# The first pair as plain products of halves instead of seven-product ones, in a sequence layer and feed-forward kernel on eight cores

### What is the reference?

```python
x = layernorm(x)                      # 1024 features
xn = x * rsqrt(mean(x*x) + eps) * norm_w
u = (xn @ in_w.T + in_b) * sigmoid(xn @ gate_w.T + gate_b)   # 1024 -> 2048
b, c, d = (u @ w.T + bias for w in (b_w, c_w, d_w))          # 2048 -> 2048
h[t] = a * h[t-1] + b[t]
y = (c * h + d) @ out_w.T + out_b                            # 2048 -> 1024
x = x0 + layernorm(x0) + y            # the two residual additions
z = layernorm(x)
x = x + (silu(z @ wg.T) * (z @ wu.T)) @ wd.T                 # 1024 -> 3072 -> 1024
```

### Which lines change?

(In the diff, the first `plain_a` and `plain_o` are TensorE's, the last `plain_o` is GpSimd's, and the changed waits and loads above it are those of `raw`.) In the first pair, stages A, BC and O form every output quadrant as a plain sum of products of halves. Each output goes to the next of seven PSUM banks, and ScalarE and VectorE read it from there straight away. The sums of the moving operand for U, CH and the first pair's xn fall away. `assemble` forms only S1 and S3 for plain units, to be saved for later pairs; the fold no longer forms them for out, and GpSimd reads out's raw blocks back from memory. The order of the raw loads changes: a21 comes last, once the buffer's previous unit is used up. The gating products, which GpSimd did, go to VectorE.

```diff
+        def plain_out(o, first, last, pairs):
+            at_ = out_at[o]
+            if first and at_ >= 7:
+                plain_read(t, *outs[at_ - 7])
+            for n, (w, x) in enumerate(pairs):
+                y = mm(pb[at_ % 7][:], w, x, first and n == 0, last and n == len(pairs) - 1)
+            if last:
+                y.then_inc(p_pl, 1)
+
+        def halves(u, r, c, src, n_k, m=None):
+            res = []
+            for kh in range(2):
+                w = STG[:, u % 2] if (r, kh) == (1, 0) else blk(u, (0, 1, None, 6)[2 * r + kh])
+                w = w if m is None else w[:, 512 * m:512 * (m + 1)]
+                res += [(w[:, 128 * k:128 * (k + 1)], src[:, k, ((0, 3), (1, 5))[kh][c]])
+                        for k in range(n_k)]
+            return res
+
+        def plain_a(u0):
+            for q, r, c in A_ORDER:
+                if (r, c) == (0, 0):
+                    weights(u0 + q, 0)
+                if q == 0 and r == 0:
+                    t.wait_ge(v_xs, 8 * (c + 1))
+                for m in range(2):
+                    plain_out(("A", q, r, c, m), True, True, halves(u0 + q, r, c, XN, 4, m))
...
+        def plain_o(u0):
+            for i in range(4):
+                for w in range(2):
+                    weights(u0 + 2 * i + w, 0)
+                for w in (0, 1) if i == 0 else (None,):
+                    for r, c in RC:
+                        if w == 1 and r == 0:
+                            plain_read(t, "BC", 15, 1, c, 1)
+                        pairs = []
+                        if w != 1:
+                            pairs += halves(u0 + 2 * i, r, c, U, 8)
+                        if w != 0:
+                            pairs += halves(u0 + 2 * i + 1, r, c, CH, 8)
+                        plain_out(("O", i, r, c, 1), w != 1, w != 0, pairs)
...
             tt(blk(u, 3), a21, blk(u, 6), ALU.add).then_inc(v_asm, 1)
+            if d["plain"]:
+                tt(blk(u, 4), blk(u, 0), a21, ALU.subtract).then_inc(v_asm, 4)
+                return
...
-            if n == 1 and f >= 4:
-                v.wait_ge(v_xs, 8 * n + f + 1)
-                moving_w(XN, f - 4, v_xn)
...
-                tt(o[:, 3], a21, o[:, 0], ALU.add).then_inc(v_ods, 1)
-                tt(o[:, 4], o[:, 1], a21, ALU.subtract).then_inc(v_ods, 1)
...
-                tt(f_o[:, 3], a21, a22, ALU.add).then_inc(v_os, 1)
-                tt(f_o[:, 4], a11, a21, ALU.subtract).then_inc(v_os, 1)
...
             if u >= 2:
-                g_.wait_ge(p_pos[2], o["last"] + 1)
+                if o["plain"]:
+                    g_.wait_ge(p_pl, o["half"])
...
-            g_.dma_start(RG[:, u % 2, 1:3, 0:sz], src[:, 0:2]).then_inc(m_raw[u % 2], 16)
-            g_.dma_start(STG[:, u % 2, 0:sz], src[:, 2]).then_inc(m_raw[u % 2], 16)
-            g_.dma_start(blk(u, 6), src[:, 3]).then_inc(m_raw[u % 2], 16)
+            g_.dma_start(RG[:, u % 2, 1:3, 0:sz], a11_12).then_inc(m_raw[u % 2], 16)
+            g_.dma_start(blk(u, 6), a22).then_inc(m_raw[u % 2], 16)
+            if o and o["plain"]:
+                g_.wait_ge(p_pl, o["done"])
+            g_.dma_start(STG[:, u % 2, 0:sz], a21).then_inc(m_raw[u % 2], 16)
...
+        def plain_o(u0):
+            g_.wait_ge(v_sub, 32)
...
+            for i in range(3):
+                raw(u0 + 2 * i + 2)
+                raw(u0 + 2 * i + 3)
```

More of the change, by code:

```diff
@@ L190, in build_nc, with plain_read, plain_done @@
     g_zs = sem("g_zs")
+    RC = [(r, c) for r in range(2) for c in range(2)]
+    A_ORDER = ([(q, r, c) for c in range(2) for q in range(2) for r in range(2)]
+               + [(q, r, c) for q in range(2, 8) for r, c in RC])
+    outs = ([("A", q, r, c, m) for q, r, c in A_ORDER for m in range(2)]
+            + [("BC", i, r, c, i % 2) for i in range(16) for r, c in RC]
+            + [("O", i, r, c, 1) for i in range(4) for r, c in RC])
+    out_at = {o: t for t, o in enumerate(outs)}
+    n_by = {"a": 0, "v": 0}
+    read_by = []
+    for o in outs:
+        e = "v" if o[4] else "a"
+        n_by[e] += 1
+        read_by.append((e, n_by[e]))
+    def plain_read(e, *o):
+        k, n = read_by[out_at[o]]
+        e.wait_ge(a_pl if k == "a" else v_pl, n)
+    def plain_done(e, *o):
+        e.wait_ge(p_pl, out_at[o] + 1)
     phases = []
@@ L211, in build_nc @@
         per = 2 if st in ("A", "FGU") else 1
-        for i in range(4 if st == "O" else n_u * per * len(ps)):
+        plain = ps[0] == 0 and st in ("A", "BC", "O")
+        for i in range(0 if plain else 4 if st == "O" else n_u * per * len(ps)):
             mqs.append((st, n_of[st]))
@@ L215, in build_nc @@
         for i in range(n_u):
-            asm = st != "O" and ps[0] == 0
+            asm = ps[0] == 0
+            ts = [t for t, o in enumerate(outs) if o[:2] == (st, i // 2 if st == "O" else i)]
+            half = 1 + max(t for t in ts if outs[t][2] == 0) if plain else 0
+            done = 1 + max(ts) if plain else 0
             idx = {"FGU": 6 * h + i, "FD": 4 * h + i}.get(st, i)
@@ L219, in build_nc @@
             z = 5 - units[-2]["z"] if asm and len(units) >= 2 else 0
-            units.append(dict(st=st, idx=idx, last=last, z=z, asm=asm,
+            units.append(dict(st=st, idx=idx, last=last, z=z, asm=asm, plain=plain, half=half, done=done,
                               n_asm=n_asm, n_re=n_re,
@@ L276, in consumed @@
         d = units[u]
+        if d["plain"]:
+            e.wait_ge(p_pl, d["done"] if sub else d["half"])
+            return
         e.wait_ge(p_pos[6 if sub else 3], d["last"] + 1)
@@ L379, in stage_two, with plain_bc @@
                             ln1_pe(*ln1_slot(ph, step), pos)
+        def plain_out(o, first, last, pairs):
[22 more added lines that the diff above has]
+                    plain_out(("A", q, r, c, m), True, True, halves(u0 + q, r, c, XN, 4, m))
+        def plain_bc(ph, u0):
+            for i in range(16):
+                weights(u0 + i, 0)
+                for j, (r, c) in enumerate(RC):
+                    if i == 0 and r == 0:
+                        plain_read(t, "A", 7, 1, c, 1)
+                    plain_out(("BC", i, r, c, i % 2), True, True, halves(u0 + i, r, c, U, 8))
+                    for pos in ((0, 1), (2, 3), (4, 5), (6,))[j]:
+                        ln1_pe(*ln1_slot(ph, i), pos)
+        def plain_o(u0):
[12 more added lines that the diff above has]
+                        plain_out(("O", i, r, c, 1), w != 1, w != 0, pairs)
         def stage_bc(ph, p, m0, u0):
@@ L560, in pe_program @@
         for ph, (st, ps, h, m0, u0) in enumerate(phases):
-            if st in ("A", "FGU"):
+            if st == "A" and ps[0] == 0:
+                plain_a(u0)
+            elif st == "BC" and ps[0] == 0:
+                plain_bc(ph, u0)
+            elif st == "O" and ps[0] == 0:
+                plain_o(u0)
+            elif st in ("A", "FGU"):
                 stage_two(ph, st, ps, h, m0, u0)
@@ L577, in scratch @@
         p = ps[0]
-        if st == "A":
-            g = 8 * p + 8
+        if p == 0 and st == "A" and tile not in (6, 7, 9):
+            plain_read(e, "A", 7, 1, 1, 1)
+        elif p == 0 and st == "BC" and tile not in (7, 9):
+            plain_read(e, "BC", 15, 1, 1, 1)
+        elif p == 0 and st == "O" and tile in (1, 3, 4):
+            plain_read(e, "O", 3, 1, 1, 1)
+        elif st == "A":
+            g = 8 * p
             if tile in (6, 7, 9):
@@ L809, in dve_program, with plain_a @@
                    4: ((10, 11), (12, 13)), 5: ((14, 15), ())}
+        UPOS = ((0, 3), (1, 5))
+        def plain_a(u0):
+            for n, (q, r, c) in enumerate(A_ORDER):
+                plain_done(v, "A", q, r, c, 1)
+                plain_read(v, "A", q, r, c, 0)
+                if q == 4 and (r, c) == (0, 0):
+                    v.wait_ge(m_ods[1], 256)
+                v.scalar_tensor_tensor(U[:, q, UPOS[r][c]], pb[out_at["A", q, r, c, 1] % 7][:],
+                                       s_bias[:, 8 * r + q:8 * r + q + 1], S[:, n % 6],
+                                       ALU.add, ALU.mult).then_inc(v_pl, 1)
+                if (q, r, c) == (1, 1, 0) or q >= 1 and (r, c) == (1, 1):
+                    assemble(u0 + q + c)
@@ new lines, in plain_bc @@
+        def plain_bc(u0):
+            for i in range(16):
+                q, m = i // 2, i % 2
+                n, r_ = 2 + i // 8, i % 8
+                if r_ == 3:
+                    ln1_mean(n)
+                    ln1_var(n)
+                for j, (r, c) in enumerate(RC):
+                    tile = PB[q % 2][2 * r + c]
+                    if m == 0:
+                        plain_read(v, "BC", i, r, c, 0)
+                        row = slice(8 * r + q, 8 * r + q + 1)
+                        if c == 0:
+                            if i == 0 and r == 0:
+                                v.wait_ge(v_ones, 2)
+                                v.wait_ge(a_oc, 1)
+                            init = s_h[:, row]
+                        else:
```

(137 more changed lines are left out.)

207 lines of the change are left out of this document (115 added, 92 removed).

### What does the profiler show before the change?

How to read it: one execution, slowest core, us unless ns; L and a number is a source line. 1 busy time by engine, 2 the same in 40 slices (tenths; PEclk the granted TensorE clock), 3 DMA queues, 4 the chain that set the end, 5 groups by cost and what they waited for, 6 DMA issues and landing times.

```text
span 2864.0 us, 42980 instructions; the slowest of 8 cores (2833.2 to 2864.0 us)
## 1 busy us (share of the span) xinstructions
PE 2622.3 (92%) x11747; PEld 1167.3 (41%) x11984; DVE 1877.4 (66%) x2654; ACT 908.2 (32%) x1487; POOL 938.3 (33%) x783
## 2 busy tenths in 40 slices
PE   5869989899999987988988999999999999899999
PEld 2324434344444432433433444444444444344444
DVE  0458697756778569645783568785667856853553
ACT  2235313125211132522541442312521114332441
POOL 3004363413211234345563323341321123433334
PEclk9979999999999998999998999999999999999999
DMA  9958989653344575488659545465343355349118
GB/s 159 199 201 194 214 205 226 205 170 110 125 129 129 197 174 152 130 233 208 162 131 272 166 133 151 155 183 177 107 128 129 123 189 164 119 131 252 56 58 252
DMA packets 216311, 472.67 MB, mean 165 GB/s; under 512 B 19984, under 2 KB 56848, under 8 KB 215568
## 3 DMA queue, kind: packets, MB, share of 16 engines
q1 hardware_dynamic: 185248, 413.27, 45.5%
q0 software_dynamic: 30832, 56.63, 12.9%
HBM read 391.71 MB, written 134.74 MB: 184 GB/s over the span
## 4 chain that ended last, share of the span: by engine, by line
PE 61%; DVE 15%; DMA 10%; issue 7%; POOL 3%; ACT 2%; SPq 2%; DVEq 1%; POOLq 0%; ACTq 0%
PE pb L312 60%; DVE ring L666 3%; DVE e L666 2%; DVE s L666 2%; DMA y<-s 2%; DMA f_d<-dw_d 2%; DMA c_x<-s 1%; DMA s<-c_x 1%; DVE hfa L666 1%; DMA c_w<-e 1%; PE pb L350 1%; DVE xn2b L666 1%; DMA ring<-dw_fgu 1%; DVE s L903 1%; DMA ring<-dw_fd 1%
## 5 line engine op out<-in xcount | busy, mean ns | idle before, releaser
L312 PE MATMUL pb<-u,ring 128*128 128x512 bf16 x4390 | 997.9, 381 | 48.4 <-DVE ring L666 18.7
L312 PEld LDWEIGHTS pb<-u,ring 128*128 128x128 bf16 x4480 | 437.1, 98 | 587.9 <-issue 73.8
L666 DVE TENSOR_TENSOR s<-pb,s 128x512 f32<-128x512 f32 x608 | 412.0, 688 | 333.2 <-PE pb L312 291.2
L312 PE MATMUL pb<-xn,ring 128*128 128x512 bf16 x1756 | 389.7, 380 | 23.4 <-DVE xn L666 18.0
L312 PE MATMUL pb<-xn2a,ring 128*128 128x512 bf16 x1319 | 312.0, 393 | 51.5 <-DVE s L666 36.0
L666 DVE TENSOR_TENSOR ring<-ring 128x1024 bf16<-128x1024 bf16 (+1 forms) x360 | 340.2, 948 | 26.3 <-DVE e L666 2.9
L1430 POOL TENSOR_TENSOR s<-s 128x512 f32<-128x512 f32 x144 | 188.5, 1310 | 476.5 <-ACT s L1131 241.2
L1129 ACT ACTIVATE s<-pb 128x512 f32<-128x512 f32 x320 | 189.4, 596 | 449.2 <-PE pb L312 417.0
L312 PE MATMUL pb<-xn2b,ring 128*128 128x512 bf16 x1316 | 298.3, 382 | 16.0 <-DVE s L666 8.7
L1430 POOL TENSOR_TENSOR ch<-s 128x512 bf16<-128x512 f32 x96 | 142.1, 1487 | 505.5 <-DVE s L666 442.2
L312 PEld LDWEIGHTS pb<-xn,ring 128*128 128x128 bf16 x1792 | 175.1, 98 | 236.2 <-issue 27.8
(11 more groups left out here) (126 smaller groups left out, 2283.8 us busy)
## 6 DMA issues: line engine op xcount, KB each, us to landing
s<-c_x SPq DMA_DIRECT2D x146, 256.0 KB, 6.0
ring<-cw_bc SPq DMA_DIRECT2D x48, 768.0 KB, 4.2
c_x<-s SPq DMA_DIRECT2D x128, 256.0 KB, 5.3
ring<-cw_o SPq DMA_DIRECT2D x32, 768.0 KB, 5.6
ring<-cw_bc SPq DMA_DIRECT2D x48, 512.0 KB, 4.5
e<-x SPq DMA_DIRECT2D x86, 256.0 KB, 4.7
ring<-cw_a SPq DMA_DIRECT2D x24, 768.0 KB, 4.1
ring<-cw_fgu SPq DMA_DIRECT2D x24, 768.0 KB, 4.4
```

Source lines behind the costliest of these rows:

```text
L312: return t.matmul(out, lhsT, rhs, start=start, stop=stop, skip_group_check=True)
L666: return v.tensor_tensor(out, a, b, op)
```

### How fast was the old version?

| | |
|---|---|
| median of 3 runs | 2865.21 us (2864.91 to 2868.99) |
| the profiled execution's own time | 2865.59 us |
| its span, slowest of 8 cores (core 2) | 2864.0 us (fastest core 2833.2) |
| TensorE matmul busy | 2622.3 us (92%), 11747 instructions |
| VectorE busy | 1877.4 us (66%) |
| ScalarE busy | 908.2 us (32%) |
| GpSimd busy | 938.3 us (33%) |
| DMA | 472.67 MB, mean 165 GB/s |

### What was predicted before the run?

The prediction took TensorE to bound the kernel where the change acts. Its terms, -20 + 14 + 3 + 5 + 9 + 25, summed to +36 us, so 2900 us, range 2880 to 2914.

### What happened to the run time?

Change in run time: +3.6%.

The changed kernel takes 2970.11 us (median of 4 runs, 2949.37 to 2985.09). The kernel before, on the same chip, takes 2865.21 us (median of three runs; 2867.1 with a fourth of 3143.2). The ratio is 1.0355, with a 95% interval of 1.0318 to 1.0393, which is about 103 us slower. A run that took over 1.5% more than the fastest of its kernel, as this fourth one did, is left out of every median and ratio here.

The account below looks back on a forecast made before the run.

Parts of the forecast that it names:

- The start of gate/in: Between fold and gate/in: TensorE's 18.00 us idle for VectorE's xn sums goes, -18, and -2 inside the fold.
- Gate/in: Gate/in of the first pair: 64 added products cost +14 us, a wait at the third unit about 3 us.
- b/c and out's entry: First pair's b/c: 236 us expected, +5, with landings of 8 to 11 us covered; 4 more at out's entry.
- Out: First pair's out stage: +9 of 14 us for products stays; late weights cost about 7 us, three times.
- The way to a faster kernel: Out's pieces land almost hidden and b/c is 10 us shorter: 2859 us; chance of faster by over 0.2% 0.10.

### Why the time rose by more than predicted

The forecast was 2900 us (2880 to 2914) and slower; the kernel took 2970. The direction and the kind of loss were right, the size was not: 33 to 36 us were forecast where 103 came.

**Main cause.** The added products are 256 x 0.2165 = 55 us, and what plain products save nearly pays for them. The loss is late weights. On core 2 the second pair starts 72.7 us later. Of this 55.4 are products and 18.3 more idle time: 43.4 us of waits for VectorE and ScalarE went, 61.7 came, nearly all for staging blocks. Another 5 come from the granted clock: what neither idle time nor products at full speed explain, mostly products at the lower level, is 16 us where it was 11. The fold ends 6 us earlier on this core, which is to be taken off. Two things make the weights late, and runs separate them. GpSimd issued the raw loads of b/c behind its LayerNorm tiles; with the loads put ahead alone, the kernel took 2912 us. And a staging block is refilled only at its unit's end; with four staging blocks instead of two, and nothing else, it took 2924 us, with both edits 2886, against 2970 and 2865. So about 80 of the 103 us are those two. On the median of the eight cores, which is 86 us slower than before, they give back 33 and 27 us singly and 63 together. On the slowest core they seem to give more alone (58 and 46 us), as the changed kernel's slowest core is one of a pair at a lower clock, and none of the ten runs of the edited kernels had such a pair.

**The start of gate/in, forecast 20 us earlier: right.** It begins at 183.0 instead of 202.8 us (median of the cores): the fold ends 2.4 us earlier, where 2 were forecast, and the wait of 18 us for VectorE's last sums of xn has become 1.

**Gate/in, forecast +17 us with 3 for a wait at its third unit: right.** 98.7 became 117.0 us. The wait was 3.1 to 4.8 us on six cores, 7.0 and 8.0 on the two that then ran at a lower clock.

**b/c and out's entry, forecast +9: the step that failed.** They took 37 us more (233.0 to 269.9). The forecast said that another unit's 13.9 us of work would cover landings of 8 to 11 us, and counted from the release of the staging block. It left out what stands ahead of the load in GpSimd's queue. In the four units of each eight that have LayerNorm tiles, loads were issued only when VectorE had handed over the tiles: 11.9 to 21 us of waits in b/c, and 12.7 to 15.1 at the entry where 4 were forecast. With the loads put ahead of the tiles the stage took 234.9 us, entry included, where the forecast had 236 + 4, and the entry's wait was 3.5 to 4.4 us. The kernel before issued each raw load ahead of its unit's first tile, and the change had turned this round, which could have been read in the code.

**Out, forecast +30 without the entry: a size off by 17.** It took 46.9 us more (99.8 to 146.7). Its three waits for the next weights came to 26 to 30 us, not to 21. On core 2 one of them is 9.3: 2.2 us for four issues and 7.1 until the last block landed. The forecast named both pieces, four issues of 0.6 us and 1 MB at the rate of 768 KB in 5.3, which make 9.5 in a row and not 7. The first 16 products after the waits took 4.90, 6.32 and 6.05 us on core 2 instead of 3.62, and the lower clock cost about 7 us in all, a term that was missing. The products brought 11 net, not 9, and 1.2 us more is a wait at the second pair's start. The mechanism was in the main as described: with all four ring blocks issued ahead of the two staging blocks the waits fell by 9 us, and with four staging blocks out took 122.7 us. The first of the waits holds one thing more. The release of its loads came 7.7 us after the last product on the unit that they overwrite, since it waits for outputs that the next unit completes.

**The slowest core, no term in the forecast.** In the profile it lies 31 us above the median core instead of 11. On it a wait of 7.96 us, which ended at 219 us, was followed by 160 us at a granted clock of 0.81 with TensorE never idle:

```profile
180.00:200.00 20.00, 18.94 (x89) 8.45 (x87) 17.27 (x26) 5.32 (x7) 0.00 (x0) 1.00 0.52 172
220.00:380.00 160.00, 160.00 (x611) 66.25 (x610) 44.59 (x61) 30.52 (x48) 14.27 (x27) 0.81 0.70 163
400.00:420.00 20.00, 18.70 (x87) 8.30 (x85) 14.01 (x16) 1.38 (x2) 11.02 (x9) 1.00 0.36 76
```

(Columns: the window, its length, busy time and count of PE, PEld, DVE, ACT and POOL, clock, DMA share, GB/s.) That is 0.262 us a product instead of 0.2165. Why this fell on two cores is not settled, nor whether the waits brought it on. Without such a pair the changed kernel took 2949 us, in one run, which is above the forecast's 2914 as well.

**Why the rest doesn't pay.** With both edits the kernel is still 21 to 22 us slower than before (ratio 1.0077). Its first pair ends 15.6 us late: 55 for products, less 20 for the start, less about 31 in b/c (128 products more, yet 229.5 us instead of 233.0), plus about 12 for the two waits left. So in this first pair the waits of the kernel before were worth about as much as the eighth product costs. With 256 products left out as well, it took 2860 us, 26 less and not 55, since the loads bound again.

**The way to a faster kernel.** It was priced at 2859 us, from out's pieces hidden (25 us) and b/c 10 us shorter. Taken off the forecast these make 2866 us, no faster than before. The kernel with both edits is near that case, with one long wait left in out and b/c 6.5 us under the 236, and took 2886.

### What carries over to other kernels?

When a change makes the consumer need less from an engine, look at what that engine's queue still has to issue, and what stands ahead of it: a load is as late as the slowest wait in front of it in program order. A buffer that is used to the very end of its unit needs a further copy where no other unit's work covers the refill: here in out, but not in b/c. Ask also when a release is signalled, not only when the buffer is last read. An idle time that a tuned kernel shows is worth only what the next limit leaves of it: here b/c's loads wanted nearly as long as the products (DMA engines 0.93 busy with the loads ahead).

### What did the runs show of the hardware?

- After waits of TensorE of 9.27, 9.02 and 7.59 us the first 16 products took 4.90, 6.32 and 6.05 us instead of 3.62 (core 2), with the granted clock at 0.84 from 545 to 640 us. The half level, 1.2 GHz against 2.4, is in those first products. Of the shorter waits some cost as well (3.19 us before 418 us: 1.7 us over the next 16 products), while behind one of 3.41 us, at 211.75, nothing was lost. The Trainium skill, "TensorE: Matmul & The Clock Gate", Part 1, says that an array that was idle starts at half rate, and the trace agrees for the three long waits.
- 611 products and statistics in 160 us at a granted clock of 0.81, on two cores (4 and 5) of one die while the other two were at 1.00 by 240 us. The same page, under "Seeing it yourself", tells of a peak-current limiter that takes the whole die to 13/16 of 2.4 GHz when three of its cores run dense matmuls. The figure agrees with 0.81; "the whole die" does not agree with this trace, where all eight cores ran them. That it is this limiter is not shown.
- Blocks of 256 KB that GpSimd issued in b/c, with a cast from f32, landed after 9.1 and 9.2 us (medians of core 2, 300 to 530 us, DMA engines 0.81 busy). In out, without a cast and with the engines 0.42 busy (560 to 707 us), they landed after 6.3 and 4.8. Cast and load changed together, so the two are not told apart.
